# Two waits added ahead of GpSimd's fp8 rounding, on tiles that the vector engine centres or norms

### What is the reference?

```
x = x + tanh(g_xattn[0]) * L0_xattn(layernorm(x), ctx)     # attention over 64 context rows
x = x + tanh(g_ffn[0])   * L0_ffn(layernorm(x))            # 8 experts, the best 2 of them weighted in
x = x + tanh(g_xattn[1]) * L1_xattn(layernorm(x), ctx)     # low-rank attention, 16 heads
x = x + tanh(g_ffn[1])   * L1_ffn(layernorm(x))

def quantized_matmul(x, w, scale):                         # in L1_ffn, for gate, up and down
    wq = w.astype(float8_e4m3fn).astype(x.dtype)
    return einsum('bsi,io->bso', x, wq) * scale
fuse = silu(quantized_matmul(x, gate_w, gate_scale)) * quantized_matmul(x, up_w, up_scale)
out  = quantized_matmul(fuse, down_w, down_scale)
```

### What does the change do?

GpSimd gets two more waits on the counter of normed tiles. Piece n = 1 of the rounding starts once `s_yn` has reached 4, and all that follows on GpSimd moves with it. The last piece, of the gate weights, starts once it has reached 6. No instruction is added, removed or resized.

```diff
@@ for j in (1, 2): for i in range(3): @@
                     piece = slice(i * FP, (i + 1) * FP)
                     n = 3 * (j - 1) + i
+                    if n == 1:
+                        pool.wait_ge(s_yn, 2 * NT)
                     pool.wait_ge(s_unit, n + 1)
                     for step in range(4):
                         chain(fp8_round(G, step, ffw[:, j, piece], ffr[:, j, piece], punit[n], prounded))
...
             piece = slice(2 * FP, 3 * FP)
+            pool.wait_ge(s_yn, 3 * NT)
             pool.wait_ge(s_fp8, GATE_STEPS)
             for step in range(4):
                 chain(fp8_round(G, step, ffw[:, 0, piece], ffr[:, 0, piece], unit, prounded))
```

### Where does the old version spend its time?

How to read it: one execution, slowest core, us unless ns; L and a number is a source line. 1 busy time by engine, 2 the same in 40 slices (tenths; PEclk the granted TensorE clock), 3 DMA queues, 4 the chain that set the end, 5 groups by cost and what they waited for, 6 DMA issues and landing times.

```text
span 135.9 us, 2315 instructions; the slowest of 8 cores (132.1 to 136.0 us)
## 1 busy us (share of the span) xinstructions
PE 121.2 (89%) x863; PEld 101.0 (74%) x863; DVE 96.9 (71%) x225; ACT 54.1 (40%) x104; POOL 73.9 (54%) x77
## 2 busy tenths in 40 slices
PE   6849999999899999999999968799997999659980
PEld 2248768787599999999999958499953597249970
DVE  0669396436975347987999996887899954961862
ACT  3056356254646144253312150153597650022830
POOL 4549000042617996525999999870089998910001
PEclk9985699999999889999998999999999999986999
DMA  4999999999999580862999300000000000000002
GB/s 74 223 328 304 358 317 326 349 323 336 329 344 327 179 216 8 209 187 65 216 235 288 115 2 0 0 7 0 0 0 5 0 0 0 0 0 0 5 0 77
DMA packets 4891, 19.54 MB, mean 144 GB/s; under 512 B 528, under 2 KB 1168, under 8 KB 4240
## 3 DMA queue, kind: packets, MB, share of 16 engines
q1 hardware_dynamic: 4880, 19.40, 47.0%
HBM read 19.13 MB, written 0.26 MB: 143 GB/s over the span
## 4 chain that ended last, share of the span: by engine, by line
PE 70%; DVE 18%; DMA 3%; issue 3%; ACT 2%; POOL 2%
PE bank L1171 17%; PE bank L1182 11%; PE bank L1283 5%; PE bank L1207 5%; PE bank L1094 4%; PE bank L1235 4%; DMA early_inputs<-in_early 3%; PE bank L1004 3%; PE bank L1036 3%; PE bank L1228 2%; PE bank L1289 2%; DVE prob_sum L739 2%; DVE probs L360 2%; PE bank L1117 2%; DVE rsqrt_steps L121 2%
## 5 line engine op out<-in xcount | busy, mean ns | idle before, releaser
L444 POOL TENSOR_TENSOR expert_lo<-expert_raw,expert_hi 128x512 fp32r<-128x512 f32 x16 | 21.1, 1340 | 29.9 <-ACT expert_hi L867 22.1
L1182 PE MATMUL bank<-expert_raw,layer_weights 128*128 128x256 f32 x64 | 16.0, 395 | 1.5 <-issue 1.5
L1182 PEld LDWEIGHTS bank<-expert_raw,layer_weights 128*128 128x128 f32 x64 | 12.0, 198 | 3.3 <-issue 1.9
L1171 PE MATMUL bank<-yT_hi,expert_hi 128*128 128x256 f32 x64 | 14.3, 305 | 0.0
L1171 PE MATMUL bank<-yT_lo,expert_hi 128*128 128x256 f32 x64 | 13.0, 285 | 0.0
L1171 PE MATMUL bank<-yT_hi,expert_lo 128*128 128x256 f32 x64 | 13.0, 285 | 0.0
L867 ACT ACTIVATE expert_hi<-expert_raw 128x1024 fp32r<-128x1024 f32 x8 | 8.5, 1060 | 11.2 <-DMA expert_raw<-in_experts 11.2
L1117 PE MATMUL bank<-zeros_bf 128*128 128x512 bf16 x35 | 11.2, 478 | 1.3 <-POOL zeros_bf L413 1.3
L907 ACT ACTIVATE q_cos_sin<-bank 128x256 f32<-128x256 f32 x16 | 5.9, 380 | 12.5 <-PE bank L1171 12.5
L1171 PEld LDWEIGHTS bank<-yT_hi,expert_hi 128*128 128x128 f32 x64 | 10.5, 193 | 0.3
L1171 PEld LDWEIGHTS bank<-yT_lo,expert_hi 128*128 128x128 f32 x64 | 10.1, 194 | 0.0
(11 more groups left out here) (188 smaller groups left out, 300.7 us busy)
## 6 DMA issues: line engine op xcount, KB each, us to landing
expert_raw<-in_experts SPq DMA_DIRECT2D x8, 512.0 KB, 11.5
layer_weights<-in_layer SPq DMA_DIRECT2D x2, 1536.0 KB, 15.2
layer_weights<-in_layer SPq DMA_DIRECT2D x1, 2560.0 KB, 13.1
ffn_raw<-in_ffn SPq DMA_DIRECT2D x3, 768.0 KB, 20.4
layer_weights<-in_layer SPq DMA_DIRECT2D x2, 1024.0 KB, 18.6
expert_raw<-in_experts SPq DMA_DIRECT2D x8, 256.0 KB, 10.0
next_inputs<-in_next SPq DMA_DIRECT2D x1, 528.0 KB, 13.0
kv_in<-in_kv SPq DMA_DIRECT2D x1, 512.0 KB, 23.3
```

The lines of the kernel that those rows point to most:

```text
L444: G.tensor_tensor(wlo[:, e % RING, cols], raw[:, e % RING, cols], whi[:, e % RING, cols].bitcast(FP32), ALU.subtract).then_inc(s_wl, 1)
L1171: last = mm(dst, ww[:, c, o:o + P], yy[:, c], start=(j + c == 0), stop=(j == 2 and c == CT - 1))
L1182: last = mm(ps_d[e % 2][:, t], act_[:, e % 2, f, t * P:(t + 1) * P], w[:, f], start=(f == 0), stop=(f == 1))
```

### What were the times without the change?

| What | us |
|---|---|
| Median of three runs (lowest to highest) | 137.72 (136.71 to 137.72) |
| The profiled execution, its own time | 137.75 |
| Its span on the slowest core (all cores: 132.1 to 136.0) | 136.0 |
| Busy in the span: PE / DVE / POOL / ACT | 121.2 / 96.9 / 73.9 / 54.1 |
| POOL, pieces n = 0 to 2 and the first three instructions of n = 3 | 68.96 to 87.80 |
| POOL idle, until the first `shift1` on POOL | 87.80 to 99.59 |
| POOL, rest of n = 3, n = 4 and n = 5, the last piece of gate | 104.56 to 120.77 |
| DVE, `rsqrt` of the second layer norm (seven instructions, POOL idle) | 89.29 to 90.49 |
| DVE, the four `gate_step` and `unit_step` instructions after it | 90.64 to 92.34 |
| DVE, third layer norm: from L505 to the first normed tile (L515) | 116.52 to 121.02 |

### What happened to the run time?

The kernel now needs 2.0% more time.

The changed kernel is slower: 139.67 us median (139.16 to 141.50) against 137.62 us for the kernel before in the same comparison, ratio 1.0199, 95% interval 1.0152 to 1.0245, or about 2.7 us. In some executions, of any kernel here, the cores of a die show a lower granted clock and the time is longer; the ratios leave these out and the medians do not, so a ratio is not the quotient of two medians. Forecast were 138.2 us and no real change. In the profiled execution the slowest core's span went from 136.0 to 137.9 us.

The account below looks back on a forecast made before the run. DVE was taken to bound both layer norms and the second softmax, PE between them. Softmax delay of 1.2 to 1.9 us (queries' gain included), less 1.1 us won later, made about 0.5 us longer: 138.2 us, range 136.3 to 139.8.

Parts of the forecast that it names:

- no real change: Whole kernel: about 0.5 us longer, 138.2 us; chance of a time within 1% 0.45.
- DVE held by POOL: Behind the second layer norm, beside POOL: rsqrt about 3.6 us instead of 1.2, four rounding steps 4 to 5 instead of 1.7.
- The slack, and so the softmax's delay: Second softmax: DVE's 3.12 us slack ahead of the first score maximum is used up; softmax 1.2 to 1.9 us later.
- two steps behind the maximum: Second softmax: the two rounding steps behind the first score maximum stretch too; no size of their own given.
- Queries earlier: Second layer norm: centring falls from 2.41 to about 0.7 us, but PE's fold work lets queries start only 0.8 us earlier.
- Third norm: Third layer norm: without POOL beside it, 4.5 us becomes about 1.7, 2.8 us won.
- The last piece: Feed-forward: POOL's last piece, 4.7 us, starts at the normed tiles, so PE stands for about 1.7 us.
- The sum: Whole kernel: softmax delay plus 1.2 to 1.9 us, less 1.1 net won later, about 0.5 us longer.
- The way to slower that was named: DVE steps beside POOL each wait out a whole POOL instruction; softmax 3 us late, 139.7 us; slower by over 1% 0.33.

### Why the prediction of no real change was wrong

The main cause of the loss: the first wait puts 13.6 us of POOL's rounding beside the DVE steps that stand ahead of the second attention's softmax, where POOL was idle for most of that time. Eight of the eleven DVE steps there, all with their operands in SBUF, took 0.3 to 1.1 us longer each on the slowest core. So the first score maximum, with which the softmax begins, comes 13.4 us after the second norm's first statistics; on seven of the eight cores it came after 9.4 to 9.6 us before. With four of these steps (DVE's part of the fp8 rounding) done earlier, in the expert stage, and both waits kept, the kernel took 137.01 us, ratio 0.9971, where the change gave 1.0199. The first wait alone gave 1.0224, the second alone 0.9824.

The forecast of no real change failed at two steps: it took the slack ahead of that maximum from one core whose PE happened to be slow, and it put the clock that PE loses in a longer idle time at nothing.

- **DVE held by POOL: right, a little small.** Beside POOL the forecast gave the second norm's rsqrt 3.6 us and the four rounding steps 4 to 5 us; they took 4.0 and 5.4 us. Instructions of two elements took 1.25 us and ended with POOL's instruction. The Trainium skill, "SBUF — State Buffer", section "Who interferes with whom", says that a DVE instruction with two SBUF inputs or in a two-port mode and a GpSimd instruction that reads SBUF exclude each other for the whole length of the one that started first; the trace agrees (DVE's end at 91.90 us, POOL's at 91.88). The Trainium skill says in the same section that DVE with at most one SBUF input outside those modes is not held; the trace agrees: two subtractions that read PSUM and one SBUF tile took 0.76 us beside POOL, and 0.76 us ahead of the feed-forward of the kernel before, with POOL idle.
- **The slack, and so the softmax's delay: the first step that failed, a term mis-sized.** The forecast let the softmax come 1.2 to 1.9 us later, with 3.12 us of DVE idle time ahead of the maximum. (Its priced terms add up to 0.8 to 1.8 us; the rest would be two steps behind the maximum that it left unpriced, and these added nothing: the second maximum moved as far as the first.) That slack was read on the slowest core, and that core's PE ran at a granted clock of 0.79 in just this stage. On core 0, with the clock at 1.00, the slack was 0.79 us, and the maximum moved by 4.05 us (9.40 to 13.45); on the slowest core by 1.73 us (11.70 to 13.43). On the seven cores other than the slowest the slack was none to 1.28 us and the maximum moved by 3.9 to 4.1 us, so the term held for one core of eight. A core that is slow before for another reason hides the loss; the others don't. Core 0's span went from 132.1 to 137.6 us.
- **PE's clock: the second step that failed, left out of the sum.** The late softmax left PE idle for 4.97 us on the slowest core. The granted clock fell, and the next 6.5 us ran at 0.58; the stretch from the first transposed probabilities to the projection took 8.65 us on core 0 for 7.51, and 8.4 to 9.0 us over all cores for 7.5. With 20 matmuls of zeros in the gap the clock stayed at 1.00, the stretch took 7.5 us on all cores, and the ratio was 1.0124 for 1.0199. On the core that the forecast had read, where its delay of the softmax was right, this term (1.2 us) is most of what it lacked. The Trainium skill, "TensorE: Matmul & The Clock Gate", section "What's actually happening", has PE at 1.2 GHz after idleness and at 2.4 GHz when it has been busy; the rows agree (0.58 behind the idle time, 1.00 with the idle time filled).
- **Queries earlier: right on core 0.** With the second norm's centring free of POOL, PE was to start the queries 0.8 us earlier; counted from the norm's first statistics it did so by 0.75 us on core 0 and by 1.53 us on core 3.
- **Third norm: right.** Forecast was 2.8 us won with POOL's last piece out of its way; from the projection to the feed-forward it was 2.74 us on core 0 (13.61 to 10.87).
- **The last piece: right, a little small.** PE was to stand 1.7 us for POOL's last rounded piece in the feed-forward; it stood 1.70 us, and gate and up took 1.97 us longer (5.92 to 7.89).
- **The sum.** By core 0: 4.05 for the maximum, 1.14 for the clock, less 2.74, plus 1.97, makes 4.4 us; by core 3 the same terms (1.73, 1.21, less 2.77, plus 1.98) make 2.1 us. The timed difference of about 2.7 us, that of whichever core is slowest, lies between; over the eight cores the five stages together grew by 2.1 to 4.4 us, 3.1 us in the median. With 0.5 us forecast, the two missed items are each larger than the forecast itself.
- **The way to slower that was named: near in time, by luck.** Forecast for it were 139.7 us, with every DVE step beside POOL waiting out a whole POOL instruction and the softmax 3 us late. The median was 139.67 us, but three of the seven rsqrt steps took 0.16 us beside POOL as with POOL idle, the maximum came about 4 us later on seven cores, and the clock was no part of that case.

### What carries over to other kernels?

Work that is held back from one critical stretch runs beside the next one: count which steps of the other engine stand there, and move those steps too; here the two waits together cost nothing once four DVE steps had gone, though the first still ate up what the second won (ratio 0.9971 with both, 0.9824 with the second alone). Read slack on several cores, and look at each core's clock in that stage: slack on a core whose PE is slow there is not slack. And if a step comes late by some microseconds, add what PE's idle time will do to its clock afterwards.

### What did the runs show of the hardware that was not expected?

Short chained DVE instructions lose as much beside POOL, in proportion, as long ones: the seven two-element steps of the rsqrt took 1.2 us with POOL idle and 4.0 us beside it, the four steps of 128x512 took 1.7 and 5.4 us. Four of the seven short ones took 0.3 to 1.1 us longer and ended as a POOL instruction did. Why core 3's PE clock stood at 0.79 behind the second norm before the change, with idle times of PE ahead of it that core 0 also had (0.57 to 0.59 us there, 0.56 and 0.80 us on core 3), was not settled.
